# An attention kernel's opening rewritten engine by engine, its gathers moved ahead of the outgoing row maxima, and two transposes of its second phase swapped

**Profile.** The page is one execution under the profiler, slowest core; times in us unless marked ns, Lnnn a source line. Parts: engine busy times, 40 slices in busy tenths (PEclk is TensorE's granted clock), DMA queues, the critical chain, the costliest instruction groups (busy, mean ns, idle before and its releaser), DMA issues.

```text
span 1420.8 us, 33083 instructions
## 1 busy us (share of the span) xinstructions
PE 1325.4 (93%) x10563; PEld 842.5 (59%) x10563; DVE 1141.8 (80%) x2921; ACT 937.7 (66%) x2570; POOL 486.0 (34%) x803
## 2 busy tenths in 40 slices
PE   4689999999999999887899999999999999999996
PEld 3345555555555555544566666666666665888885
DVE  5678999999999999875778777777877776777876
ACT  2257888888888888875556665666666663565553
POOL 4435666666666666532000100010000100233232
PEclk8679999999999999999999999999999999999997
DMA  2222333333233333210100110000000001232221
GB/s 58 72 67 75 78 79 80 78 81 79 77 76 97 97 79 81 75 41 16 31 24 24 35 48 24 23 30 28 24 24 24 31 16 30 73 88 83 83 86 30
DMA packets 101965, 79.63 MB, mean 56 GB/s; under 512 B 13780, under 2 KB 95124, under 8 KB 101796
## 3 DMA queue, kind: packets, MB, share of 16 engines
q1 hardware_dynamic: 100948, 77.38, 19.8%
q10 hardware_dynamic: 848, 0.15, 0.1%
HBM read 49.70 MB, written 27.79 MB: 55 GB/s over the span
## 4 chain that ended last, share of the span: by engine, by line
PE 49%; ACT 1%; issue 1%; DVE 1%; POOL 0%; POOLq 0%; DVEq 0%; ACTq 0%
PE b_g L1222 4%; PE b_psZ L1251 4%; PE b_psD L1174 4%; PE b_g L1235 4%; PE b_psZ L1185 4%; PE d_psO L1777 4%; PE d_psH L1769 4%; PE b_psR L1228 3%; PE b_psM L1284 2%; PE b_psR L1244 2%; PE b_psL L1213 2%; PE b_psM L1296 1%; PE b_psM L1304 1%; PE d_psG L1795 1%; PE b_psL L1209 1%
## 5 line engine op out<-in xcount | busy, mean ns | idle before, releaser
L695 DVE TENSOR_REDUCE a_MX<-a_psS 128x4 f32<-128x1024 f32 x256 | 312.3, 1220 | 33.6 <-PE a_psS L287 33.3
L535 ACT ACTIVATE a_PT<-a_psE 128x512 f32<-128x512 f32 x504 | 273.3, 598 | 45.6 <-PE a_psE L304 45.6
L1634 POOL TENSOR_TENSOR b_SWB<-b_b2col,b_SW 128x128 f32<-128x128 f32 x65 | 26.0, 400 | 337.6 <-ACT b_SW L1368 337.6
L318 PE MATMUL a_psV<-a_PT,a_VX 128*32 128x256 f32 x2048 | 137.0, 385 | 0.2 <-ACT a_PT L535 0.2
L287 PE MATMUL a_psS<-a_KS,a_QS 48*128 48x256 f16 x1024 | 103.2, 280 | 22.2 <-DVE a_MX L695 18.1
L304 PE MATMUL a_psE<-a_QS,a_KS 50*128 50x256 bf16 x1008 | 97.9, 271 | 6.6 <-ACT a_PT L535 5.4
L1404 ACT ACTIVATE b_PR<-b_psL,b_mx 128x128 f32<-128x128 f32 x260 | 92.5, 366 | 2.8 <-DVE b_mx L1526 2.8
L1398 ACT ACTIVATE b_HT<-b_psR 128x512 f32<-128x512 f32 x65 | 38.8, 597 | 73.2 <-PE b_psR L1228 73.2
L1502 DVE SCALAR_TENSOR_TENSOR b_DZ<-b_U,b_psD 128x512 f32<-128x512 f32 x65 | 44.8, 689 | 52.0 <-PE b_psD L1174 51.0
L287 PEld LDWEIGHTS a_psS<-a_KS,a_QS 48*128 48x128 bf16 x1024 | 30.2, 95 | 95.0 <-DVE a_MX L695 61.3
L318 PEld LDWEIGHTS a_psV<-a_PT,a_VX 128*32 128x32 f32 x2048 | 53.4, 109 | 51.1 <-issue 28.5
(11 more groups left out here) (287 smaller groups left out, 3435.8 us busy)
## 6 DMA issues: line engine op xcount, KB each, us to landing
a_KS<-kparts SPq DMA_DIRECT2D x64, 192.0 KB
a_QS<-qparts SPq DMA_DIRECT2D x128, 96.0 KB
qparts<-a_QP SPq DMA_DIRECT2D x64, 96.0 KB, 2.2
a_X<-x_in SPq DMA_DIRECT2D x32, 128.0 KB, 3.3
kparts<-a_KP SPq DMA_DIRECT2D x64, 64.0 KB, 2.1
x<-a_X SPq DMA_DIRECT2D x32, 128.0 KB, 1.8
b_X<-x SPq DMA_DIRECT2D x32, 128.0 KB, 2.2
zT<-b_XT SPq DMA_DIRECT2D x32, 128.0 KB, 1.7
```

Of the source, the lines that this page charges most:

```text
L318: mm = nc.tensor.matmul(psV[32 * h:32 * h + 32, 0:T], VX[:, b % UV, kt, at:at + 32], PT[:, gg, kt, h, :], start=(gg == 0 and kt == 0), sto ...
L535: nc.scalar.activation(PT[:, g % 2, :, h + s, :], shifted_bank(b, p, s), ACT.Exp).then_inc(S["exp"], 1)
L695: nc.vector.reduce_max(MX[:, b % 2, :].rearrange("q (s n) -> q s n", s=2)[:, :, 2 * p:2 * p + 2], psS[:], AX.X).then_inc(S["max"], 1)
```

**Old kernel.**

| | us |
|---|---|
| median of 3 runs (lowest, highest) | 1422.38 (1422.34, 1424.63) |
| profiled execution: its own time | 1422.85 |
| profiled execution: span of the trace | 1420.8 |

**Reference program.**

```python
x = x + attn_a(_layernorm(x))   # 16 heads of 8: below
x = x + ffn(_layernorm(x))      # token-shifted, sigmoid gate, squared relu
x = x + attn_b(_layernorm(x))   # windowed attention, an MLP, one gradient step on it over all tokens
x = x + ffn(_layernorm(x))

# attn_a
q, k, v = projections of two affine layernorms of x
q, k = rotary(q, x), rotary(k, x)            # radius = clip((x @ rh_w + rh_b) / 100, 0.5, 2)
qn, kn = _ln(q, ln_w, ln_b), _ln(k, ln_w, ln_b)   # over the 8 channels of each head
attn = softmax(qn @ kn.T / sqrt(8))
out = (attn @ v) @ out_w + out_b
```

**Modification.** The step body now begins at c = 2. What segments 0 and 1 need before that is written out for each engine in an `opening`, in an order that interleaves them. `centred` and `squared` become two functions, the semaphores of the stored parts are one each for keys and queries, and `gather` is split in the same way. Of segment 0's gathers the second half is issued by ScalarE. Clears of value buffers 4 to 7 go to GpSimd. TensorE gets dummy matmuls (`keep_busy`), in the opening and one after each piece of the scores in steps 2 and 3. In SyncE's body the gathers come ahead of the outgoing maxima. In the second phase the transposes of a segment (`zT`) come ahead of those of the probabilities (`pt`), on TensorE and ScalarE.

```diff
@@ first phase @@
-    parts_out, max_out, x2_out = ring("parts_out", 2), ring("max_out", 2), ring("x2_out", 2)
+    k_out, q_out, max_out, x2_out = ring("k_out", 1), ring("q_out", 1), ring("max_out", 2), ring("x2_out", 2)
-        for c in range(-2, B + 4):
+        for c in range(2, B + 4):
@@ sync @@
-        def gather(b):
-            wait_dma(sp, parts_out, b, dmas=4)
+        def gather_k(b, halves=(0, 1)):
+            wait_dma(sp, k_out, b, dmas=2)
             for s in range(2):
                 wait(sp, f"e{s}_ps", b - UK, per=NP)
-            for s in range(2):
...
+            for s in halves:
...
+        def gather_q(b, halves=(0, 1)):
+            wait_dma(sp, q_out, b, dmas=2)
+            for s in halves:
...
         def body(c):
+            if on(c - 1):
+                gather_k(c - 1)
+                gather_q(c - 1)
             if on(c - 3):
                 max_rows_out(c - 3)
-            if on(c - 1):
-                gather(c - 1)
             if on(c + 2):
                 load_next(c + 2)
...
+        parts(0)
+        gather_k(0, (0,))
+        gather_q(0, (0,))
+        load(3)
+        parts(1)
@@ tensor @@
+        def keep_busy(n):
+
+            for _ in range(n):
+                nc.tensor.matmul(psE[0][:, 0, :], ident[:], cosT[:], start=True, stop=True)
...
-                if c == 0 and p == 1:
-                    out_bias()
                 if on(c - 2):
                     scores(c - 2, p)
+                    keep_busy({2: 1, 3: 1}.get(c, 0))
...
-        bias_columns()
+        def opening():
+
+            bias_columns()
+            z_t(0)
+            proj_q(0)
+            proj_v(0)
+            keep_busy(2)
+            out_bias()
+            centre(0)
+            z_t(1)
+            keep_busy(2)
+            var(0)
+            proj_q(1)
+            proj_v(1)
+            keep_busy(3)
+            hr_t(0)
+            keep_busy(4)
+            centre(1)
+            keep_busy(2)
+            var(1)
+            z_t(2)
+            keep_busy(6)
+            hr_t(1)
+            proj_v(2)
+            keep_busy(1)
@@ scalar @@
+        def gather_k_low():
...
+            wait_dma(act, k_out, 0, dmas=2)
+            act.dma_start(kz, kv.unsqueeze(1).broadcast_to([2 * HD, 3, NP * T])).then_inc(gathered[0], 16)
+        def gather_q_low():
...
+            wait_dma(act, q_out, 0, dmas=2)
+            for k in range(2):
+                act.dma_start(qz[24 * k:24 * k + 24, :], qv).then_inc(gathered[0], 16)
+        z_t(0)
+        proj_v(0)
+        squared(0)
+        centred(0)
+        z_t(1)
+        proj_v(1)
+        spread(0)
+        qk_parts(0)
+        centred(1)
+        squared(1)
+        gather_k_low()
+        z_t(2)
+        spread(1)
+        gather_q_low()
+        qk_parts(1)
+        proj_v(2)
@@ vector @@
-                if c == 0 and p == 0:
-                    out_bias()
-                if c == 0 and 1 <= p < UV:
-                    clear_values(p)
+        def opening():
+
+            stats(0)
+            prepare()
+            dve.wait_ge(S["bcol"], 1)
+            stats(1)
+            clear_values(1)
+            cosine(0)
+            sine(0)
+            out_bias()
+            clear_values(2)
+            variance(0)
+            for k in range(8):
+                rsqrt(0, k)
+            cosine(1)
+            normed(0)
+            sine(1)
+            stats(2)
+            clear_values(3)
+            variance(1)
+            for k in range(8):
+                rsqrt(1, k)
+            normed(1)
@@ gpsimd @@
+        def clear_values(u):
+            nc.gpsimd.memset(VX[:, u, :, :], 0.0).then_inc(S["zeros"], 1)
...
+        def opening():
+
+            power(0)
+            z(0)
+            radius(0)
+            power(1)
+            z(1)
+            clip(0)
+            radius(1)
+            x_bias(0)
+            weights()
+            clip(1)
+            x_bias(1)
+            qk_parts(0)
+            power(2)
+            z(2)
+            radius(2)
+            pool.wait_ge(S["zeros"], 1 + 3 * 4)
+            clear_values(4)
+            clear_values(5)
+            qk_parts(1)
+            clear_values(6)
+            clear_values(7)
@@ second phase, tensor @@
+            if s % 2 == 1 and seg((s + 3) // 2):
+                zT((s + 3) // 2)
             if tile(s + 1):
                 pt(s + 1)
             if tile(s):
                 pred(s)
-            if s % 2 == 1 and seg((s + 3) // 2):
-                zT((s + 3) // 2)
```

More of the change, by code:

```diff
@@ L209, in parts @@
             for s in range(2):
-                sp.dma_start(dram["kparts"][b % 2, s].rearrange("k r t -> r k t"), KP[64 * s:64 * s + 64, :, :]).then_inc(parts_out[b % 2], 16)
+                sp.dma_start(dram["kparts"][b % 2, s].rearrange("k r t -> r k t"), KP[64 * s:64 * s + 64, :, :]).then_inc(k_out[0], 16)
             wait(sp, "ql", b)
             for s in range(2):
-                sp.dma_start(dram["qparts"][b % 2, s].rearrange("k r t -> r k t"), QP[64 * s:64 * s + 64, :, :]).then_inc(parts_out[b % 2], 16)
-        def gather(b):
-            wait_dma(sp, parts_out, b, dmas=4)
+                sp.dma_start(dram["qparts"][b % 2, s].rearrange("k r t -> r k t"), QP[64 * s:64 * s + 64, :, :]).then_inc(q_out[0], 16)
+        def gather_k(b, halves=(0, 1)):
+            wait_dma(sp, k_out, b, dmas=2)
             for s in range(2):
                 wait(sp, f"e{s}_ps", b - UK, per=NP)
-            for s in range(2):
+            for s in halves:
                 kv = dram["kparts"][b % 2, s].rearrange("k (d p) t -> (k d) (p t)", d=HD)
+                kz = KS[64 * s:64 * s + SHIFT_ROW, b % UK, :, :].rearrange("r p t -> r (p t)")
+                sp.dma_start(kz, kv.unsqueeze(1).broadcast_to([2 * HD, 3, NP * T])).then_inc(gathered[b % UK], 16)
+        def gather_q(b, halves=(0, 1)):
+            wait_dma(sp, q_out, b, dmas=2)
+            for s in halves:
                 qv = dram["qparts"][b % 2, s].rearrange("m (d p) t -> d m (p t)", d=HD)
-                kz = KS[64 * s:64 * s + SHIFT_ROW, b % UK, :, :].rearrange("r p t -> r (p t)")
                 qz = QS[64 * s:64 * s + SHIFT_ROW, b % UK, :, :].rearrange("r p t -> r (p t)")
-                sp.dma_start(kz, kv.unsqueeze(1).broadcast_to([2 * HD, 3, NP * T])).then_inc(gathered[b % UK], 16)
                 for k in range(2):
@@ L347, in proj_q @@
                 pe.wait_ge(S["bcol"], 1)
+                pe.wait_ge(S["wall"], 2)
+            wait(pe, "zT", b)
             if 1 <= b < 7:
                 wait(pe, "square", b - 1)
+                wait(pe, "centred", b - 1)
             nc.tensor.matmul(psA[:, 0:T], wall[:, 0:P], ZT1[:], start=True, stop=True)
@@ L431, in ffn_kr @@
             wait(pe, "square", b + 6)
+            wait(pe, "centred", b + 6)
             if b >= B - 6:
@@ L496, in body @@
                 yield c, p
-        bias_columns()
+        def opening():
[22 more added lines that the diff above has]
+            keep_busy(1)
+        opening()
         def closing():
@@ L572, in centred, with squared @@
             nc.scalar.activation(CS[:], psA[:], ACT.Copy).then_inc(S["centred"], 1)
+        def squared(b):
+            wait(act, "c_ps", b)
             wait(act, "var_ps", b - 1)
@@ L583, in qk_parts @@
             wait(act, "normed", b)
-            wait_dma(act, parts_out, b - 1, dmas=4)
+            wait_dma(act, k_out, b - 1, dmas=2)
+            wait_dma(act, q_out, b - 1, dmas=2)
             nc.scalar.activation(KP[:, 0, :], QK[:, T:2 * T], ACT.Copy).then_inc(S["kh"], 1)
@@ L624, in body @@
                         centred(c)
+                        squared(c)
                 if p == 3:
@@ L646, in body @@
                 yield c, p
+        def gather_k_low():
+            kv = dram["kparts"][0, 1].rearrange("k (d p) t -> (k d) (p t)", d=HD)
+            kz = KS[64:64 + SHIFT_ROW, 0, :, :].rearrange("r p t -> r (p t)")
+            wait_dma(act, k_out, 0, dmas=2)
+            act.dma_start(kz, kv.unsqueeze(1).broadcast_to([2 * HD, 3, NP * T])).then_inc(gathered[0], 16)
+        def gather_q_low():
+            qv = dram["qparts"][0, 1].rearrange("m (d p) t -> d m (p t)", d=HD)
+            qz = QS[64:64 + SHIFT_ROW, 0, :, :].rearrange("r p t -> r (p t)")
+            wait_dma(act, q_out, 0, dmas=2)
[17 more added lines that the diff above has]
+        proj_v(2)
         def closing():
@@ L714, in cosine @@
         def cosine(b):
-            if b == 0:
-                prepare()
-                dve.wait_ge(S["bcol"], 1)
             wait(dve, "q_ps", b)
@@ L985, in body @@
         def body(c):
-            if c == 1:
-                weights()
             if on(c):
@@ L1011, in body @@
                 yield c, p
+        def clear_values(u):
+            nc.gpsimd.memset(VX[:, u, :, :], 0.0).then_inc(S["zeros"], 1)
+            pool.wait_ge(S["zeros"], 2 + 3 * u)
+            ones = VX[:, u, :, :].rearrange("p t (m g c) -> p (t m) g c", g=2, c=4 * 32)
```

(7 more changed lines are left out.)

**Outcome.** Faster: a run takes 1.4% less time than it did.

The changed kernel took 1403.05 us (median of 4 runs, 1401.96 to 1404.79) against 1422.91 us (the kernel before, median of 4 runs, one more than in the table of before): ratio 0.9861, 95% interval [0.9848, 0.9874]. That is 19.9 us less, where 16 was forecast. The profiled executions differ by 20.6 us in span.

The account below looks back on a forecast made before the run. The prediction saw nothing saturated in the opening, segments 0 and 1 running one after the other, and everything behind in lockstep. Its terms, 5 + 6 + 2 + 3 = 16 us, took 1422.4 to 1406 us, between 1396 and 1415.

Parts of the forecast that it names:

- The start of the scores: Opening: first scores follow segment 0's own gathers instead of segment 1's chain, near 36 us instead of 41.37, 5 us earlier.
- The clock: Three steps from 41.37 to 100.12 us: dummy matmuls hold the clock up, 1 to 3 us each, about 6 us.
- Gathers ahead of the maxima: First phase: rows come back ahead of the next gathers' queueing, so waits go in part of 28 steps, 2 us.
- The swap: Second phase: earlier transpose copies remove the projections' wait, 8.2 us in 30 segments, over half hidden by matmuls: 3 us.
- The other side: Maxima queued behind gathers land 0.3 us later in 28 steps, dummies fail: 8 us lost, 5 gained, 1425; slower 0.07.

**Why the prediction was right, and which terms were not.**

The kernel got faster by 19.9 us (ratio 0.9861, interval 0.9848 to 0.9874), mainly for two reasons. The new opening starts the scores 6 us earlier and, by its dummy matmuls, keeps TensorE's clock up in the next steps: with the two changes of order undone, so that the opening was left, the kernel took 1410.9 us, 11 less. The swap of the second phase (a segment's transposes ahead of those of the probabilities) takes 0.30 us from nearly every segment: alone it brought 1416.1 us, 6 less, and 16.02 us a segment became 15.72. Together that is 17 us; the changed kernel, timed in two series of runs, was 19.9 and 16.2 us faster. The forecast was 16 us in four terms. A step, below, is the time from one segment's query projection to the next one's; scores begin with step 2.

**The start of the scores, forecast 5 us: right, 6.25.** The prediction's step was that they would follow segment 0's own gathers instead of segment 1's chain. Before, the first scores began at 41.37 us behind segment 1's transposes and segment 2's projection on TensorE, without a wait for data. In a second trace of the changed kernel, in one without dummy matmuls and in one with all of segment 0's gathers issued by SyncE they end a wait for the gathered queries, at 36.74, 35.76 and 34.05 us. Over all traces they began at 34.0 to 36.7 us with the new opening and at 41.4 to 42.5 with the old one. TensorE's timeline of these three, in this order:

```profile
36.74 0.39 PE L296 MATMUL a_psS<-a_KS,a_QS 48*128 48x256 f16 x4 [1.15 <-DMA a_QS<-qparts]
```

```profile
35.76 0.61 PE L296 MATMUL a_psS<-a_KS,a_QS 48*128 48x256 f16 x4 [1.67 <-DMA a_QS<-qparts]
```

```profile
34.05 0.39 PE L296 MATMUL a_psS<-a_KS,a_QS 48*128 48x256 f16 x4 [1.71 <-DMA a_QS<-qparts]
```

Of the 6.25 us, 3.6 lie ahead of the store of segment 0's keys (27.72 to 24.14 us) and 2.7 between it and the scores (13.65 to 10.98). Of the 3.6, some 2.3 are the clears that no longer stand between the steps of the inverse square root. VectorE's timeline, the variance and the last step of the inverse square root, first of the kernel before, with the two clears between them (MEMSET), then of the changed one, which has none there:

```profile
19.34 0.23 DVE L735 TENSOR_TENSOR a_psB<-a_psB,a_erad 128x64 f32<-128x64 f32 x1 [2.21 <-PE a_psB L376]
...
20.52 0.91 DVE L666 MEMSET a_VX<- 128x1024 f32 x1 [0.16 <-issue]
...
22.46 0.91 DVE L666 MEMSET a_VX<- 128x1024 f32 x1 [0.20 <-issue]
...
23.71 0.23 DVE L756 SCALAR_TENSOR_TENSOR a_hr<-a_psB,a_hr 128x64 f32<-128x64 f32 x1
```

```profile
18.49 0.23 DVE L811 TENSOR_TENSOR a_psB<-a_psB,a_erad 128x64 f32<-128x64 f32 x1 [2.60 <-PE a_psB L393]
...
20.59 0.22 DVE L832 SCALAR_TENSOR_TENSOR a_hr<-a_psB,a_hr 128x64 f32<-128x64 f32 x1
```

That is 4.37 us against 2.10. By these lines it was taking the clears out of the chain that helped, not giving them to GpSimd: with the four clears of GpSimd back on VectorE, behind segment 0's chain, the kernel took 1403.04 us. Nor did the second queue help: with all of segment 0's gathers on SyncE it took 1402.3 us. The Trainium skill, in "DMA: Bandwidth & Descriptors" (Queues, rings and completion order), says that SyncE's and ScalarE's queues each have one ring on each of the same 16 DMA engines. One queue being as fast as two fits that; no trace here shows the rings. What the earlier start is worth at the end shows without the dummy matmuls: the changed kernel without any took 1411.0 us, 5 less than the kernel before with the swap alone.

**The clock, forecast 6 us: right in kind, 4.05 in the first trace, and not a fixed number.** The prediction's step was that dummy matmuls in the waits for the row maxima hold the clock up at little cost. Without any dummy the kernel took 1411.0 us, and its steps 2 to 4 20.1 to 20.6 us each at a granted clock down to 0.50, the lower of the two levels (1.2 GHz). With one behind each of the eight pieces of the scores in steps 2 and 3, as in the change, the clock still fell somewhere in these steps, at another place in each trace: in the two series the changed kernel took 1403.05 us (1402.0 to 1404.8) and 1405.55 us (1399.5 to 1407.9). With two a piece, and segment 0's gathers all on SyncE, the trace showed the upper level (2.4 GHz) from 50 to 70 us and steps of 17.3 to 18.1 us; the kernel took 1401.65 us. Its steps 2 to 4 took 52.8 us together against 58.75 in the kernel before: the 6 us of the forecast come back once the clock is held. The Trainium skill, "TensorE: Matmul & The Clock Gate" (Part 1), says that the clock has these two levels, that activity releases the throttle, and that the place of the switch varies from run to run; the traces agree.

**Gathers ahead of the maxima, forecast 2 us: the size fits, 2.4, the reason was wrong.** The prediction's step was that the row maxima return sooner because they no longer queue behind the gathers. The waits did go. But with the maxima ahead of the gathers again all but one stayed away (its step took 18.46 us, the others around it 18.23). With the clock held by two dummies a piece, the two orders took 1401.65 and 1401.14 us. In the kernel before, splitting the gathers alone, keys first and then queries, left nearly all steps at 18.23 us. Nor were the waits all for the maxima: of the 2.2 us that TensorE stood for these transfers in the kernel before, 1.4 ended with the gathered queries. Its waits (us in total, times, longest):

```profile
PE a_psS L287 <- DMA a_QS<-qparts: 1.4, 4, 0.6
PE a_psE L304 <- DMA a_QS<-maxrows: 0.8, 4, 0.3
```

Why the maxima land earlier with the split was not shown. With their return issued 15.3 to 15.4 us into the step in both, the step took 18.69 us in the kernel before and 18.39 with the split. With the swap alone, two steps whose return was issued 0.8 us later than usual, while the gathers were on time, took 18.23 and 18.24 us. So the time of that issue alone doesn't make the wait.

**The swap, forecast 3 us: mis-sized, 6 to 8.** The prediction's step took the projections' wait for the transposed copy, 8.2 us of weight-load idle over 30 segments, 0.27 each, and had matmuls hide more than half of it. Alone, the swap took 5.9 us off the median (the interval of its ratio is 4 to 9 us) and 7.7 off the trace's span; 0.30 us went from most segments. With the transposes moved only behind those of the probabilities, which takes away that wait alone, a segment took 15.83 us: 0.19 us were lost to the wait, so matmuls hid a third of it. The other 0.11 us were a gap that the prediction didn't have. By the timelines TensorE waits there for ScalarE's copy of the hidden layer ahead of the probabilities' transposes, and the moved transposes fill that; no run tested the gap by itself.

**The other side didn't come.** The prediction's strongest way to a slower kernel was that maxima queued behind the gathers would come too late. No trace with the gathers first shows a wait for them. In the changed kernel's first trace they went out 0.2 to 2.1 us later in steps 7 to 28 (8.8 us into the step before), but SyncE had no gathers left behind them, so their return was issued earlier in all but one of these steps, at 11.5 to 14.8 us against a usual 14.35. The 1425 us of that way also left out the swap's 3 us, which doesn't depend on it; with them its own sum is 1422.

That the sum came near was in part luck: two errors partly cancelled, the swap 3 to 5 us better than forecast, the clock 2 us less in that trace. What stays open is the passage from the first phase to the second. Two kernels that differ by 0.15 us where segment 31 is projected, late in the first phase, were 3.0 us apart at segment 3 of the second, and nothing was tried there.

**What to carry to other kernels.**

An opening in which two segments run through the steady-state body one behind the other is worth writing out: the gain is in work taken out of the first segment's chain and in starting the pipeline on that segment's data, not on the second one's. On an engine that is over 90% busy, take starts from starts: a gap of 0.1 us that the list of waits doesn't name is worth some 3 us of a trace when it comes back 30 times. Before a change of order gets the credit, undo it alone; and where the clock moves a total by several microseconds from run to run, hold it first, then compare.

**What the runs showed that I had not expected.**

One program, timed five times on one chip, spread over 8.4 us (1399.51 to 1407.89). Two executions' traces differ by 0.7 to 1.4 us in each of the steps 2 to 4, in which the clock falls at another place each time, and both have 18.23 to 18.24 us for the steps 7 to 28. The median of a few runs can't show an edit there that is worth 2 us.
